# Node-major LSTM states in a four-layer graph network kernel

### What is the reference?

```python
h = relu(einsum('ts,bsh->bth', adj, x @ Wg0 + bg0))
h = relu(einsum('ts,bsh->bth', adj, h @ Wg1 + bg1))
for p in range(1, MAX_SKIP + 1):              # h: [batch, T = 64 nodes, 256]
    nw = Tv // p
    wins = h[:, :nw * p, :].reshape(Bv * nw, p, Hd)
    last = _lstm_last(Wih[p - 1], Whh[p - 1], bih[p - 1], bhh[p - 1], wins)
    idx = jnp.arange(nw) * p + (p - 1)
    h = h.at[:, idx, :].set(last.reshape(Bv, nw, Hd))
x = layernorm(x + h)
...
_, U = jnp.linalg.eigh(L_norm)                # layer 2, from adj alone
```

### What was edited?

The transposed states are laid out with the node outermost and the 16 graphs of a node contiguous. A tile now takes a range of windows of all 16 graphs; the 21 windows of three nodes are split into 11 and 10. ScalarE writes the states of the graph layers in that order. The hidden state of the last step of windows of four is written by GpSimd graph by graph into the buffer `HF` (the place of `HT`), and ScalarE copies the other three nodes of each window there.

```diff
-def graphs_of(p):
-    return {1: 4, 2: 8, 3: 8, 4: 16}[p]
-
-
-def width(p):
-    return graphs_of(p) * (T // p)
+def windows_of(p, tile):
+
+    return {1: [(0, 16), (16, 16), (32, 16), (48, 16)], 2: [(0, 16), (16, 16)], 3: [(0, 11), (11, 10)],
+            4: [(0, 16)]}[p][tile]
+
+
+def width(p, tile):
+    return windows_of(p, tile)[1] * GB
+
+
+def by_node(buf, kc):
+
+    return buf[:, kc, :].rearrange("q (t b) -> q t b", b=GB)
 
 
 def windows(buf, kc, p, tile, step):
 
-    g = graphs_of(p)
-    nw = T // p
-    return buf[:, kc, :].rearrange("q (b t) -> q b t", t=T)[:, g * tile:g * tile + g,
-                                                            step:step + (nw - 1) * p + 1:p]
-
-
-def cells(ap, p):
-    return ap.rearrange("q (b w) -> q b w", b=graphs_of(p))
+    w0, nw = windows_of(p, tile)
+    first = w0 * p + step
+    return by_node(buf, kc)[:, first:first + (nw - 1) * p + 1:p, :]
+
+
+def cells(ap):
+    return ap.rearrange("q (w b) -> q w b", b=GB)
...
+        HF = HT
...
-                if step == p - 1:
+                if step < p - 1:
+                    out = cells(HS[:, step % 2, tile, fc, 0:n])
+                elif p < MAX_SKIP:
                     out = windows(HB, fc, p, tile, step)
                 else:
-                    out = cells(HS[:, step % 2, tile, fc, 0:n], p)
+                    out = HF[:, fc, :].rearrange("q (b t) -> q t b", t=T)[:, step::p, :]
                 pool.wait_ge(S.tanh_sb, u + 1)
-                g.tensor_tensor(out, cells(go, p), cells(gg, p), ALU.mult).then_inc(S.h_sb, 1)
+                g.tensor_tensor(out, cells(go), cells(gg), ALU.mult).then_inc(S.h_sb, 1)
...
                 pe.wait_ge(S.h_sb, NU)
+                pe.wait_ge(S.kept_sb, 2)
...
-                            last = mm(out[:, j, t * D + fc * P:t * D + (fc + 1) * P], HB[:, fc, tok:tok + P],
+                            last = mm(out[:, j, t * D + fc * P:t * D + (fc + 1) * P], HF[:, fc, tok:tok + P],
...
             for h in range(2):
-                empty(H2 + h, HT[:, :, h * HN:(h + 1) * HN], ACT.Relu)
+                act.wait_ge(S.filled, H2 + h + 1)
+                for c in range(2):
+                    last = a(by_node(HT, c).rearrange("q t b -> q b t")[:, 8 * h:8 * h + 8, :],
+                             banks(H2 + h)[:, c, :].rearrange("q (b t) -> q b t", t=T), ACT.Relu)
+                last.then_inc(S.emptied, 1)
...
+                if (p, step) == (MAX_SKIP, 1):
+
+                    act.wait_ge(S.h_sb, windows_done(MAX_SKIP, 0))
+                    a(HF[:, fc, :].rearrange("q (b w s) -> q b w s", w=T // MAX_SKIP, s=MAX_SKIP)[:, :, :, 0:MAX_SKIP - 1],
+                      HB[:, fc, :].rearrange("q (w s b) -> q b w s", s=MAX_SKIP, b=GB)[:, :, :, 0:MAX_SKIP - 1],
+                      ACT.Copy).then_inc(S.kept_sb, 1)
```

More of the change, by code:

```diff
@@ L140, in __init__ @@
             sem("ig_gates_sb"), sem("f_gate_sb"), sem("cell_sb"), sem("tanh_cell_sb"), sem("hidden_sb"))
+        self.kept_sb = sem("states_of_other_nodes_by_graph")
         self.pool_own = sem("pool_own")
@@ L374, in _ @@
             for u, (p, tile, step, fc) in enumerate(UNITS):
-                n = width(p)
+                n = width(p, tile)
                 gi, gg, gf, go = (GATE[:, (LSTM + u) % SLOTS, q, 0:n] for q in (0, 1, 2, 3))
```

### Where does the old version spend its time?

One profiled execution on the slowest core, in us unless ns is written; L12 is line 12 of the kernel. 1 busy time (PEld: TensorE's weight loads), 2 busy tenths in 40 slices (PEclk: granted clock), 3 DMA queues, 4 the chain that ended last, 5 costly groups with the idle time before them and its releaser, 6 DMA issues. The chain is left out here.

```text
span 613.9 us, 8045 instructions; the slowest of 8 cores (605.2 to 613.9 us)
## 1 busy us (share of the span) xinstructions
PE 539.2 (88%) x2153; PEld 366.8 (60%) x2153; DVE 459.8 (75%) x2893; ACT 159.8 (26%) x343; POOL 168.7 (27%) x237
## 2 busy tenths in 40 slices
PE   4999888989999969989969769899999589987875
PEld 4466666777888855556446527344685447764543
DVE  4655888888677684476575999999999545778996
ACT  1112343122322222111023524111102414651224
POOL 1305533133322221032131505000000402105794
PEclk9977899999999978989886998999999699997799
DMA  6994000000000000000000000000000001300002
GB/s 160 335 299 147 2 1 2 1 2 1 2 0 2 2 0 1 1 1 1 1 1 2 0 1 2 1 1 2 0 2 0 10 1 34 69 0 1 1 0 69
DMA packets 11713, 17.67 MB, mean 29 GB/s; under 512 B 2322, under 2 KB 8852, under 8 KB 11668
## 3 DMA queue, kind: packets, MB, share of 16 engines
q1 hardware_dynamic: 8768, 14.51, 7.7%
q0 software_dynamic: 1664, 1.57, 1.4%
q10 hardware_dynamic: 1236, 1.08, 0.7%
HBM read 14.54 MB, written 1.05 MB: 25 GB/s over the span
## 5 line engine op out<-in xcount | busy, mean ns | idle before, releaser
L484 PE MATMUL ps_a<-arena,lstm_weights 128*128 128x256 f32 (+1 forms) x792 | 209.4, 421 | 0.8 <-issue 0.8
L484 PEld LDWEIGHTS ps_a<-arena,lstm_weights 128*128 128x128 f32 x792 | 148.6, 200 | 41.4 <-issue 19.4
L749 ACT ACTIVATE arena<-ps_a,w_bias 128x256 f32<-128x256 f32 (+1 forms) x126 | 46.7, 448 | 157.6 <-PE ps_a L484 157.4
L928 DVE TENSOR_SCALAR scalars<-ps_a 128x1 int32<-128x1 int32 x62 | 9.8, 158 | 96.0 <-PE ps_a L442 96.0
L484 PE MATMUL ps_a<-arena,w 128*128 128x512 f32 x128 | 55.9, 594 | 0.0
L442 PE MATMUL ps_a<-M_and_identity,scalars 64*128 64x128 f32 x124 | 32.2, 342 | 25.0 <-DVE scalars L980 24.9
L442 PEld LDWEIGHTS ps_a<-M_and_identity,scalars 64*128 64x128 f32 x124 | 19.6, 198 | 54.9 <-DVE scalars L980 41.9
L702 ACT ACTIVATE arena<-ps_a 128x1024 f32<-128x1024 f32 x20 | 20.5, 1024 | 98.6 <-PE ps_a L484 98.6
L382 POOL TENSOR_TENSOR arena<-arena 128x256 f32<-128x256 f32 (+1 forms) x18 | 11.7, 647 | 122.5 <-ACT arena L749 122.5
L1402 POOL TENSOR_TENSOR b_pro_low<-b_srcT,b_at_low 128x512 fp32r<-128x512 f32 x24 | 34.5, 1459 | 38.4 <-DVE b_at_low L1833 32.1
L484 PEld LDWEIGHTS ps_a<-arena,w 128*128 128x128 f32 x128 | 24.0, 190 | 29.5 <-issue 29.5
(11 more groups left out here) (416 smaller groups left out, 1073.8 us busy)
## 6 DMA issues: line engine op xcount, KB each, us to landing
lstm_weights<-in_WihT SPq DMA_DIRECT2D x4, 1024.0 KB, 12.8
lstm_weights<-in_WhhT SPq DMA_DIRECT2D x3, 1024.0 KB, 18.7
w<-in_L_W SPq DMA_DIRECT2D x1, 2048.0 KB, 27.0
w<-in_L_W SPq DMA_DIRECT2D x1, 1024.0 KB, 24.9
out<-lstm_weights SPq DMA_DIRECT2D x4, 256.0 KB, 2.2
x<-in_x SPq DMA_DIRECT2D x1, 512.0 KB, 6.6
x<-in_x ACTq DMA_DIRECT2D x1, 512.0 KB, 8.3
w_g<-in_Wg ACTq DMA_DIRECT2D x2, 256.0 KB
```

What stands on the lines that cost most here:

```text
L484: ins = nc.tensor.matmul(out, lhsT, rhs, **flags)
L749: return a(GATE[:, (LSTM + u) % SLOTS, q, 0:n], gate_ps(LSTM + u, q, n), func, bias=bias[:, b:b + 1])
```

### What were the times without the change?

| what | value |
|---|---|
| time, median of 3 runs (range) | 626.95 us (622.58 to 637.0) |
| span of the profiled execution, slowest core | 613.9 us (cores 605.2 to 613.9) |
| TensorE busy, matmul (PE) | 539.2 us, 88% |
| TensorE busy, weight load (PEld) | 366.8 us, 60% |
| VectorE busy (DVE) | 459.8 us, 75% |
| ScalarE busy (ACT) | 159.8 us, 26% |
| GpSimd busy (POOL) | 168.7 us, 27% |
| L484, LSTM matmuls (ps_a from arena and lstm_weights) | 792 records, 209.4 us busy |

### What did the forecast say?

TensorE and VectorE wait for each other once per reflection, so the slower sets the pace. Gains of 28 and about 10 us, less about 2 and 3, make 33 of 627 us: 594 us predicted, range 584 to 607.

### Did it help?

Faster: a run takes 6.1% less time than it did.

The kernel went from 628.68 us (median of 4 runs, 622.58 to 637.0) to 588.12 us (4 runs, 587.05 to 588.94): a ratio of 0.9386 with a 95% interval of 0.9281 to 0.9492, or 32 to 45 us less. In some executions the cores of one die run at a lower granted clock and the time is some per cent longer; the ratio and the times of the experiments leave those out, so 0.9386 is not the quotient of the two medians, which is 0.9355.

What follows compares the result with a forecast made beforehand.

Steps and rivals of the forecast that it cites:

- 120 records at 0.236 us: LSTM matmuls, windows of four: 120 records reading every fourth element would each lose 0.236 us, 28 us in all.
- a recurrence that is hidden less well and a lower clock: Last LSTM stage: recurrence hidden by half as much TensorE time, and lower clock after a stall, costing about 3 us.
- VectorE's own turn would soon bind: LSTM, windows of three: 176 records at 0.083 us less give 15 us, but VectorE's pace limits the gain to about 10.
- eight periods that fall from 5.74 to 4.2 us: LSTM, windows of three: eight strided periods of fourteen fall from 5.74 us to some 4.2, giving about 10 us.
- Runs of 16 are read like neighbours: LSTM matmuls: after the change moving operands come in runs of 16 elements, assumed to be read like contiguous ones.
- ScalarE's writes and copies: ScalarE's transposing writes and its two extra copies would cost about 2 us.
- 38 us from the records: LSTM matmuls: gain of 28 us in windows of four and about 10 us in windows of three.
- The way to a slower kernel: LSTM reads: runs of 16 no faster than every fourth element, adding some 38 us, giving 665 us; slower: chance 0.02.

### Why was the prediction right?

**The main cause** is the spacing of the elements that TensorE streams in. Before, with windows of four nodes 14 records took 6.59 us where they read every fourth float32 and 3.29 us where they read neighbours; with windows of three 22 records took 5.2 against 3.40 us. The LSTM records lost 41.0 us of TensorE's time, and the typical core's span fell by 36 us. Reading neighbours in the old layout, with all else as it was, took the stage of windows of four from 98.2 to 76.7 us; reading every fourth element in the new layout brought that stage from 73.5 back to 95.5 us. With both sizes read side by side in the old layout the two stages lost 30 of the 35 us that the change takes from them.

**Windows of four.** The forecast had 120 records at 0.236 us, 28 us, less about 3 us for a recurrence that is hidden less well and a lower clock. The stage lost 24.7 us. On the profiled cores the LSTM records of the stage add to 79.6 us before and 53.8 us after, so they gave 25.8 us. The missing 2.5 us lie in the first 18 records, most of which ran at 1.2 GHz in either kernel (granted clock 0.50), and there the spaced read costs little more: the first 4 took 2.15 us before and 2.07 us after, the next 14 took 6.69 and 4.92 us. For the recurrence the rows show 0.70 us at most: that is the only wait for GpSimd in the stage, at its start, and the first records of the stage even started 3.55 us after the last ones of windows of three instead of 4.73 us. TensorE's waits for VectorE in the stage went from 8.6 to 9.3 us.

**Windows of three.** The forecast said that VectorE's own turn would soon bind and cut 15 us to 10 us; the stage lost 10.2 us. The rows show that step: the stage's LSTM records went from 61.9 to 47.2 us, 14.6 us less, and TensorE's wait for VectorE there rose from 0.7 to 4.8 us (medians of the cores), 4.0 us more. Over the whole kernel that wait rose by 3.7 us, from 24.9 to 28.6 us, most of the difference between the 41.0 us that the LSTM records lost and the 36 us that the stages lost. The forecast's working is looser than its result: eight periods that fall from 5.74 to 4.2 us make 12.3 us and not the 10 us that it wrote, so that the written term fits to 0.2 us is luck.

**Runs of 16 are read like neighbours.** This was the assumption on which the forecast stood. In windows of two and four every group of 14 records that ran at full clock took 3.29 us after the change, and runs of only 4 did as well.

**The writes.** The forecast took off 2 us for ScalarE's writes and copies. The last two writes of the graph layer's states ahead of the LSTM took 1.88 us instead of one of 1.02 us, about 0.9 us on the path; the two extra copies took 1.51 us each, in a part of the LSTM where ScalarE otherwise waits for TensorE, and the stage shows no trace of them.

**All of it reaches the end.** From the end of the LSTM to layer 2 every core took 166 us before and after.

**The size.** The forecast was 33 us: 38 us from the records, less 3 us for the recurrence and the clock, less 2 us for the writes. The two stages gave 34.9 us where that sum has 35. Such a close fit is partly luck. Inside it one loss and one gain cancel that the forecast did not see: the reads alone gave 21.5 to 22.0 us in windows of four (made side by side in the old layout, spaced again in the new one), and the new tiles gave 2.7 to 3.2 us more there. With reads side by side the new tiles saved TensorE busy time: the old layout had a second stretch at a lower clock (0.72 on average over 6 us) that the new one had not. The kernel before had such stretches too, but its spaced reads lost next to nothing by them (6.58 us for 14 records at 0.72 on average). With spaced reads the new tiles saved idle time instead, 8.6 us down to 6.1 us, and 1.2 us of that is the earlier start named above. In windows of three the 1.8 us that the new tiles gave is less waiting for VectorE, 6.6 us down to 4.8 us. Which property of the tiles shifts the two engines so was not isolated. Windows of two, which the forecast left out, could give 1.2 us: 14 of their 112 spaced records took 3.44 us before and 3.29 us after. The stage of windows of one and two lost 1.0 us, but it differs by 2 to 3 us from core to core, and TensorE waits 11 us for VectorE in it, so this part is not shown. The medians of the runs differ by 40.6 us, and without the slowest run before (637.0 us) by 38.8 us; the 3 to 5 us beyond the stages lie within the interval of 32 to 45 us and no row explains them.

**The way to a slower kernel** that the forecast named, that runs of 16 with jumps between them cost like single spaced elements, did not come: it would have shown as 6.59 us for 14 records, and they took 3.29 us.

### What carries over to other kernels?

In a timeline, compare records of the same shape and granted clock that differ only in how the moving operand lies in memory: if one takes twice as long, the layout is the cost, and the count of such records times the difference bounds the gain. Put an axis that every tile takes whole (here the 16 graphs) innermost, so that strides fall on outer axes; runs of four float32 were enough here, and two nearly so. Then take off what the engine in lockstep keeps for itself, and compare stages on all cores, not the slowest core's span, which here hid 8 of 36 us behind a late start.

### What did the runs show of the hardware?

The cost of a spaced read does not follow TensorE's clock. Before the change, 14 records that read every fourth float32 took 6.69 us at a granted clock of 0.50 (1.2 GHz) for most of them, 6.58 us at 0.72 on average, and 6.59 us at 1.00 (2.4 GHz). Records that read neighbours do follow it: 14 of them took 4.98 us at 0.72 on average in the old layout with reads side by side, and 3.29 us at 1.00. The timeline of the kernel before, with a group of windows of two in front, and its stretches, LSTM records alone (TensorE and weight load busy, then clock, DMA share, GB/s):

```profile
100.09 3.44 PE L484 MATMUL ps_a<-arena,lstm_weights 128*128 128x256 f32 x14
...
228.69 6.69 PE L484 MATMUL ps_a<-arena,lstm_weights 128*128 128x256 f32 x14
...
265.67 6.58 PE L484 MATMUL ps_a<-arena,lstm_weights 128*128 128x256 f32 x14
```

```profile
229.00:231.00 2.00, 2.00 (x5) 1.43 (x5) 0.50 0.00 0
231.00:233.00 2.00, 2.00 (x6) 1.31 (x5) 0.50 0.01 4
...
236.00:242.00 6.00, 6.00 (x14) 2.69 (x14) 1.00 0.00 0
...
266.00:272.00 6.00, 6.00 (x14) 3.28 (x12) 0.72 0.00 0
```

With every fourth float32 (16 bytes apart) a record of 256 columns takes 6.59 / 14 = 0.471 us, 1.84 ns a column. If each 16 bytes entered cost that much, every third element would cost three quarters of it: 22 records of 168 columns would take 22 x 168 x 0.75 x 1.84 ns = 5.1 us, an estimate from these rows, and 5.08 to 5.22 us were measured. By the same estimate every second element and runs of two would cost half of it, 0.92 ns a column, which is what neighbours take at full clock; they took 3.44 and 3.48 us for 14 records against 3.29 us.

The Trainium skill says on its page "SBUF — State Buffer", section "Specifications (TRN2)", that the memory has lines of 16 bytes and that full bandwidth needs at least two hits in a line. The runs here agree to within 6%, a hit being an element read from the line: with one hit a line 14 records took 6.59 us, with two hits 3.44 to 3.48 us, with four 3.29 us.

ScalarE shows something like it. Its groups after the change, by shape (busy us, mean ns):

```profile
L714 ACT ACTIVATE arena<-ps_a 128x1024 f32<-128x1024 f32 x18 | 18.4, 1024 | 94.8 <-PE ps_a L495 94.8
...
L750 ACT ACTIVATE arena<-ps_a 128x512 f32<-128x512 f32 x4 | 3.8, 1036 | 9.3 <-PE ps_a L495 9.3
...
L777 ACT ACTIVATE arena<-arena 128x768 f32<-128x768 f32 x2 | 3.0, 1514 | 0.0
```

A contiguous write of 1024 elements takes 1024 ns, a write of 512 elements 64 bytes apart 1036 ns, and a copy that reads 768 elements 64 bytes apart 1514 ns: about twice as much an element. A contiguous write of 512 elements elsewhere in the kernel (line 1699) took 597 ns on average, so 64 bytes apart cost 1.7 times as much in an instruction of that size. GpSimd's products, whose inputs are contiguous, show no such cost for their writes: 256 elements took 733 ns on average before, with writes two and four elements apart among them, and the 36 products of hidden states took 24.1 us before and 24.0 us after.
